# Turning the first two token tiles of a mixture-of-experts stage: the order on the tensor engine, and one wait in the load queue

## The chip, the cores and the metric

The kernel runs on one core of one Trainium2 chip. The metric is the device time of one execution in microseconds: the median before the change is 154.62 us, over three runs that lie between 154.17 and 154.82 us. Beside these stands one execution that was profiled: 153.7 us, of which 151.9 us lie between its first and its last instruction. All times of day in this document ("at 113.04") count from that first instruction.

## The reference

A block of gated cross attention is followed by a gated mixture of eight experts, all in 32 bits. x is 4 x 256 x 128, the context is 4 x 256 x 96, there are 8 heads of 64, and each expert has weights of 128 x 512 and 512 x 128. Cut to what matters:

```
q, k, v = layernorm(x) @ W_q, context @ W_k, context @ W_v      # 8 heads of 64
x = x + tanh(g_xattn) * (softmax(mask(q k^T / 8)) v @ W_o + b_o)
n = layernorm(x)
expert = argmax(softmax(n @ Wr + br))                            # one of 8 for each token
out = 0
for i in range(8):
    h = relu((n * (expert == i)) @ W1[i] + b1[i])
    out = out + h @ W2[i] + b2[i]
x = x + tanh(g_ffn) * out
```

## The kernel before

The program is written out engine by engine; an engine runs its own list in order, and semaphores are the only link between lists. There are 1024 tokens in 8 blocks of 128.

The first part, some 103 us, is attention in 16 steps of one batch and two heads. The second part routes: for each block TensorE makes logits and ranks, VectorE turns them into a row number, and GpSimd sends the block's rows (the residual and the normalised row of each token, and its number: 257 words) to a table `routed` in memory, sorted by expert. Each expert's tokens are filled up to whole tiles of 128, which makes up to 15 tiles. VectorE works out where each tile starts (`tile_row`) and which expert it belongs to (`tile_w1`, `tile_w2`, `sel`).

The third part, which the change touches, goes tile by tile:

- Loading. ScalarE's queue issues tile 0 (line 605), SyncE's queue issues tiles 1 to 14 (lines 336 to 341). Both wait until all rows have been sent (`rows_sent`). Each tile has a semaphore of its own, `tile_loaded[k]`. The tiles have 15 places of their own, so no load waits for a place.
- `turn_xs(k)` (line 1218): TensorE turns the tile's normalised half over, into bank `bank_s1[k % 2]`. It waits for the tile's load.
- `keep_xs(k)` (line 608): ScalarE copies the turned tile to `xsT[:, k % 2]` and raises `xs_kept`.
- `up(k)` (line 1224): TensorE multiplies by the first weights, in two halves, each into a bank of its own (shown as `banks_s` and `bank_pv`). It waits for `xs_kept` and for the copy of the expert's weights, `take_w1(k)` on VectorE. In the trace each 32-bit product stands as two records, so `up` has 8.
- `relu(k)` (line 614): ScalarE adds the bias and clips, half by half, and raises `h_kept` after each half.
- `down(k)` (line 1236): it waits for the first half, reads the place of the second weights into a register (line 1242), adds the constant part of the other experts (line 1244), and multiplies by the second weights (line 1248).
- `finish(k)` (line 936) on VectorE and a scattered store by GpSimd (line 494).

ScalarE's own list at the start of this part is `keep_xs(0)`, `keep_xs(1)`, `relu(0)`, `keep_xs(2)`, `relu(1)`, and on in pairs of `keep_xs(k + 2)` and `relu(k + 1)`:

```
            for k in range(-2, TILES):
                if k + 2 < TILES:
                    keep_xs(k + 2)
                if 0 <= k + 1 < TILES:
                    relu(k + 1)
```

TensorE's list there is `up(k + 1)`, `turn_xs(k + 2)`, `down(k)`, after its own beginning with the first two tiles. Ahead of it stand 21 products that nothing reads (lines 1210 to 1215), while the rows are sent and the tiles come.

Of the kernel before, what the change touches and what calls it, by code (L numbers as in the profile page):

```python
# [34 lines left out]
def gated_xattn_moe(nc, x, ctx, mask, g_xattn, g_ffn, w_q, w_k, w_v, w_o, b_o, w1, b1, w2, b2, w_r, b_r, out):  # L35
# [7 lines left out]
    JB = J // P  # L43
    NB = B * IB
    E, _, F = w1.shape
    FC = F // P
    T = B * S
    TILES = T // P + E - 1
# [14 lines left out]
    with ExitStack() as stack:  # L63
# [6 lines left out]
        def sem(name):  # L70
            return stack.enter_context(nc.semaphore(name))
# [142 lines left out]
        tile_loaded = [sem(f"tile_loaded{k}") for k in range(TILES)]  # L214
# [26 lines left out]

        TAIL = [("rank", last - 1), ("totals",)]
        uses = [("mask",)] + [u for t in range(-LEAD, PAIRS) for _, u in misc_uses(t)] + TAIL
        turn = {u: n for n, u in enumerate(uses)}

# [3 lines left out]
        def emptied(eng, *use):  # L249
            eng.wait_ge(s["misc_emptied"], turn[use] + 1)  # L250
# [20 lines left out]
        def tile_start(eng, k):  # L271
            return eng.value_load(tile_row[0:1, k:k + 1], min_val=0, max_val=ROWS - P)

        def load_tile(eng, k, start):
            eng.dma_start(tile_places[k][:, :], routed[bass.ds(start, P), :]).then_inc(tile_loaded[k], 16)
# [7 lines left out]
        @block.sync  # L283
        def _(sp):
            xg = x.rearrange("b (n p) d -> p (b n) d", p=P)
            sp.dma_start(x_sb[:, 0:4, :], xg[:, 0:4, :]).then_inc(ld_x[0], 16)
            sp.dma_start(wk_sb[:, :], w_k).then_inc(s["ld_wk"], 16)
            sp.wait_ge(s["lines_zeroed"], 1)
            for at in (0, DH):
                sp.dma_start(mask_line_words[at:at + 1, :], mask.rearrange("(a b) j -> a (b j)", a=1))\  # L290
                  .then_inc(s["ld_mask_line"], 16)
            sp.dma_start(mask_words[:, :], mask.rearrange("b (n p) -> (b n) p", p=P // 4)).then_inc(s["ld_mask_rows"], 16)
            sp.dma_start(wv_sb[:, :], w_v).then_inc(s["ld_wv"], 16)
            for g in range(1, G):
                sp.dma_start(x_sb[:, 4 * g:4 * g + 4, :], xg[:, 4 * g:4 * g + 4, :]).then_inc(ld_x[g], 16)
            sp.dma_start(bo_sb[:, :], b_o.partition_broadcast(P)).then_inc(s["ld_bo"], 16)
            sp.dma_start(wo_sb[:, :, :], w_o.rearrange("(h p) d -> p h d", p=P)).then_inc(s["ld_wo"], 16)
            sp.dma_start(wr_sb[:, :], w_r).then_inc(s["ld_wr"], 16)
            sp.dma_start(br_sb[:, :], b_r.partition_broadcast(P)).then_inc(s["ld_br"], 16)
            sp.dma_start(b1_rows[:, :], b1.rearrange("e (c p) -> (e c) p", p=P)).then_inc(s["ld_b1"], 16)  # L300
            sp.dma_start(b2_rows[:, :], b2).then_inc(s["ld_b2"], 16)


            def pad_rows(a, n):

                sp.wait_ge(s["pads_made"], 2)
                sp.dma_start(routed.rearrange("(n p) c -> p n c", p=P)[:, a:a + n, :],
                             pad[:, None, :].broadcast_to([P, n, ROW])).then_inc(s["padded"], 16)

            def load_experts(e, n):  # L310
                w2v = w2_sb[:, :].rearrange("p (e c d) -> p e c d", e=E, c=FC)
                sp.dma_start(w1_sb[:, e:e + n, 0:F], w1.rearrange("e p f -> p e f")[:, e:e + n, :]).then_inc(s["ld_w1"], 16)
                sp.dma_start(w2v[:, e:e + n, :, :], w2.rearrange("e (c p) d -> p e c d", p=P)[:, e:e + n, :, :])\
                  .then_inc(s["ld_w2"], 16)


            for b in range(B):
                for half in range(2):
                    emptied(sp, "max", b, half)
                    half_n = 2 * b + half  # L320
                    if half_n == 0:
                        sp.wait_ge(s["rows_zeroed"], 1)
                    if half_n >= MAX_SLOTS:
                        sp.wait_ge(s["s2_ready"], 2 * (half_n - MAX_SLOTS + 1) * JB)
                    for at in (0, DH):
                        sp.dma_start(neg_rows[at:at + 1, half_n % MAX_SLOTS, :].bitcast(F32),
                                     neg_max[:, half_n, :].bitcast(F32)).then_inc(row_set[half_n], 16)
                    i = 2 * b + half - 1
                    for a in pad_starts[3 * i:3 * i + 3] if i >= 0 else []:
                        pad_rows(a, min(PAD_TILES, ROWS // P - a))  # L330
                    e = W_EXPERTS * (2 * b + half - (2 * B - w_loads))
                    if e >= 0:
                        load_experts(e, min(W_EXPERTS, E - e))


            sp.wait_ge(s["tile_rows_ready"], 1)
            start = tile_start(sp, 1)
            sp.wait_ge(s["rows_sent"], 16 * NB)
            load_tile(sp, 1, start)
            for k in range(2, TILES):  # L340
                load_tile(sp, k, tile_start(sp, k))

        @block.gpsimd
# [607 lines left out]
        def _(pe):  # L951
# [266 lines left out]
            def turn_xs(k):  # L1218
                pe.wait_ge(tile_loaded[k], 16)
                if k >= 2:  # L1220
                    pe.wait_ge(s["xs_kept"], k - 1)
                pe.transpose(bank_s1[k % 2][:, 0:P], tile_places[k][:, D:2 * D], ident[:, :]).then_inc(s["xs_turned"], 1)  # L1222

            def up(k):
                pe.wait_ge(s["xs_kept"], k + 1)
                pe.wait_ge(s["w1_taken"], k + 1)
                if k >= 2:
                    pe.wait_ge(s["h_kept"], 2 * (k - 1))
                for half in range(2):
                    for c in range(FC // 2):  # L1230
                        i = half * FC // 2 + c
                        mm = pe.matmul(h_bank(k, half)[:, c * P:(c + 1) * P], w1_tile[:, k % 2, i * P:(i + 1) * P],  # L1232
                                       xsT[:, k % 2, :], start=True, stop=True)
                    mm.then_inc(s["h_ready"], 1)

            def down(k):
                pe.wait_ge(s["h_kept"], 2 * k + 1)
                if k == 0:
                    pe.wait_ge(s["c_kept"], 1)
                if k >= 2:  # L1240
                    pe.wait_ge(s["y_kept"], k - 1)
                off = pe.value_load(tile_w2[0:1, k:k + 1], min_val=0, max_val=(E - 1) * F)
                dst = y_bank(k)[:, 0:D]
                pe.matmul(dst, sel[:, k:k + 1].broadcast_to([P, P]), c_x[:, :], start=True, stop=False)
                for c in range(FC):
                    if c == FC // 2:
                        pe.wait_ge(s["h_kept"], 2 * k + 2)
                    mm = pe.matmul(dst, hT[:, k % 2, c * P:(c + 1) * P], w2_sb[:, bass.ds(off + c * D, D)],  # L1248
                                   start=False, stop=(c == FC - 1))
                mm.then_inc(s["y_ready"], 1)  # L1250

            pe.wait_ge(s["tile_sel_ready"], 1)
            for k in range(-2, TILES):
                if k == -2:
                    for first_tile in range(2):
                        turn_xs(first_tile)
                if 0 <= k + 1 < TILES:
                    up(k + 1)
                if k + 2 < TILES and k >= 0:
                    turn_xs(k + 2)  # L1260
                if k >= 0:
                    down(k)
# [24 lines left out]
```

## Time and profile before

| what | value |
|---|---|
| median of three runs | 154.62 us (154.17 to 154.82) |
| the profiled execution | 153.7 us, span 151.9 us |
| TensorE busy | 136.2 us (90% of the span) |
| VectorE busy | 89.9 us (59%) |
| ScalarE busy | 75.1 us (49%) |
| GpSimd busy | 65.4 us (43%) |
| mean granted clock of TensorE | 0.976 |
| from the issue of tiles 0 and 1 to the first turn | 110.27 to 113.17 us |
| from the first turn to the last product of the tiles | 113.17 to 146.1 us |

Busy time is a share of the whole span, over stages with different limits. The chain of waits, read back from the last instruction, tells which engine or transfer was the last that each step waited for. PEld is the loading of TensorE's weights, which overlaps its products. SPq and ACTq are the issues of transfers on the queues of SyncE and ScalarE.

### The profile page before, as it was taken

The numbers are of one execution on the slowest core, as the hardware profiler recorded it, in microseconds if no ns is written. First come the engines' busy times: TensorE is split into PE (matmuls) and PEld (weight loads), VectorE is DVE, ScalarE is ACT, GpSimd is POOL, SyncE is SP. The second block draws the span as 40 slices with busy tenths as digits, with TensorE's granted clock in tenths as the row PEclk, the third lists the DMA queues.
The fourth block names the chain that finished last, engine by engine and source line by source line (L and its number), as shares of the span: only waits on it lengthen the run. The fifth ranks groups of instructions, "written<-read, shape, count | busy, mean of one in ns | idle before, by whom it ended". The sixth has DMA issues, their size and how long they took to land.

```text
span 151.9 us, 3521 instructions
## 1 busy us (share of the span) xinstructions
PE 136.2 (90%) x1203; PEld 112.5 (74%) x1203; DVE 89.9 (59%) x236; ACT 75.1 (49%) x185; POOL 65.4 (43%) x86
## 2 busy tenths in 40 slices
PE   5979868989999999999999899796959999999940
PEld 5958657758767877779666577485949999999940
DVE  0596985786658975789784675966711343433210
ACT  1545626667676466673647536201016555665700
POOL 7763003667863313333165333726400444554460
PEclk9999999999999999999999999999599999999995
DMA  4950000693945929669569450111143452000000
GB/s 125 234 151 0 5 1 0 221 289 120 325 103 195 306 74 310 165 165 286 144 195 289 99 184 0 37 39 69 69 121 115 136 137 85 9 25 29 19 0 0
DMA packets 20852, 18.52 MB, mean 122 GB/s; under 512 B 2915, under 2 KB 19088, under 8 KB 20836
## 3 DMA queue, kind: packets, MB, share of 16 engines
q1 hardware_dynamic: 18340, 15.94, 37.1%
q0 software_dynamic: 864, 1.58, 3.2%
q10 hardware_dynamic: 1632, 0.79, 2.1%
q8 instruction: 10, 0.16, 0.4%
q14 instruction: 6, 0.05, 0.1%
HBM read 8.10 MB, written 10.59 MB: 123 GB/s over the span
## 4 chain that ended last, share of the span: by engine, by line
PE 73%; DVE 9%; DMA 9%; issue 3%; ACT 2%; POOL 2%; SPq 0%; ACTq 0%; POOLq 0%
PE bank_pv L1080 9%; PE banks_s L1062 7%; PE banks_s L1232 5%; PE banks_s L1055 4%; PE bank_pv L1232 4%; PE bank_q L1248 4%; PE bank_misc L1248 4%; PE bank_misc L1093 4%; PE bank_pv L1084 4%; DMA wq_sb<-in_L_xattn_W_q_dram 3%; PE banks_s L1020 3%; PE banks_s L1024 3%; DVE maxima L708 2%; PE bank_misc L976 2%; PE bank_q L976 2%
## 5 line engine op out<-in xcount | busy, mean ns | idle before, releaser
L438 POOL TENSOR_TENSOR p_sum<-probs 128x512 f32<-128x512 f32 x16 | 20.7, 1291 | 41.8 <-ACT probs L563 35.9
L563 ACT ACTIVATE probs<-banks_s,mask_bias 128x512 f32<-128x512 f32 x32 | 21.3, 685 | 10.2 <-PE banks_s L1062 10.2
L708 DVE TENSOR_REDUCE maxima<-banks_s 128x4 f32<-128x1024 f32 x16 | 19.6, 1223 | 10.7 <-PE banks_s L1024 10.5
L1080 PE MATMUL bank_pv<-probs,v_sb 128*64 128x256 f32 x128 | 17.3, 392 | 0.0
L494 POOL DMA_INDIRECT out_dram<-a_place,probs x7 | 7.5, 1067 | 16.7 <-DVE a_place L936 16.7
L932 DVE COPY w_tile<-w_sb 128x516 f32 x15 | 6.4, 430 | 13.3 <-issue 7.9
L612 ACT ACTIVATE xsT<-banks_s 128x128 f32<-128x128 f32 x15 | 4.1, 277 | 20.0 <-PE banks_s L1222 20.0
L1080 PEld LDWEIGHTS bank_pv<-probs,v_sb 128*64 128x64 f32 x128 | 7.7, 136 | 4.5 <-ACT probs L563 0.4
L533 ACT ACTIVATE qk_hi<-bank_q 128x512 fp32r<-128x512 f32 x13 | 7.8, 598 | 5.3 <-PE bank_q L978 5.2
L702 DVE TENSOR_TENSOR qk_lo<-bank_q,qk_hi 128x512 fp32r<-128x512 f32 x13 | 8.9, 687 | 2.4 <-ACT qk_hi L533 2.1
L1055 PE MATMUL banks_s<-neg_rows,first_rows 64*128 64x512 f32 x32 | 8.0, 493 | 2.4 <-DVE maxima L708 1.4
L494 POOL DMA_INDIRECT out_dram<-x_sb,rows x7 | 7.3, 1036 | 6.5 <-DVE x_sb L936 6.2
L621 ACT ACTIVATE a_place<-banks_s,w_tile 128x128 f32<-128x128 f32 x30 | 9.3, 366 | 0.9 <-PE banks_s L1232 0.9
L1084 PE MATMUL bank_pv<-p_sum,ones_v 128*64 128x256 f32 x64 | 9.7, 380 | 0.0
L719 DVE SCALAR_TENSOR_TENSOR r_u<-r_t,r 128x256 f32<-128x256 f32 x16 | 9.2, 577 | 0.5
L621 ACT ACTIVATE a_place<-bank_pv,w_tile 128x128 f32<-128x128 f32 x30 | 9.5, 381 | 0.0
L572 ACT ACTIVATE r_ln<-bank_pv 128x256 f32<-128x256 f32 x16 | 6.0, 374 | 7.1 <-PE bank_pv L1084 7.1
L1232 PE MATMUL banks_s<-xsT,w_tile 128*128 128x128 f32 x60 | 9.3, 277 | 0.3 <-ACT xsT L612 0.3
L452 POOL DMA_INDIRECT routed<-rows,slot x8 | 8.2, 1019 | 3.0 <-issue 1.2
L1232 PE MATMUL bank_pv<-xsT,w_tile 128*128 128x128 f32 x60 | 9.2, 275 | 0.0
L1248 PE MATMUL bank_misc<-w_sb,a_place 128*128 x64 | 8.5, 275 | 0.0
L717 DVE TENSOR_TENSOR r_t<-bank_pv,r 128x256 f32<-128x256 f32 x16 | 6.7, 416 | 2.7 <-ACT r L576 2.7
(223 smaller groups left out, 339.4 us busy)
## 6 DMA issues: line engine op xcount, KB each, us to landing
routed<-pad SPq DMA_DIRECT2D x13, 642.5 KB, 6.8
w_sb<-in_L_ffn_W_dram SPq DMA_DIRECT2D x4, 768.0 KB, 6.9
rows<-routed SPq DMA_DIRECT2D x8, 128.5 KB, 2.1
w_sb<-in_L_ffn_W_dram SPq DMA_DIRECT2D x2, 512.0 KB, 5.5
probs<-routed SPq DMA_DIRECT2D x6, 128.5 KB, 2.2
x_sb<-in_x_dram SPq DMA_DIRECT2D x2, 256.0 KB, 4.7
ctx_sb<-in_ctx_dram ACTq DMA_DIRECT2D x2, 192.0 KB, 5.0
wq_sb<-in_L_xattn_W_q_dram ACTq DMA_DIRECT2D x1, 256.0 KB, 4.8
```

The lines of the kernel that those rows point to most:

```text
L438: pool.tensor_tensor(p_sum[:, n % 2, :], probs[:, n % 2, 0, :], probs[:, n % 2, 1, :], ALU.add)\
L494: pool.indirect_dma_start(out=out.rearrange("b n d -> (b n) d"), out_offset=token, in_=y_out(k), in_offset=None, bounds_check=T - 1, oob_i ...
L563: act.activation(probs[:, n % 2, jb, :].rearrange("p (k n) -> p k n", k=2), banks_s2[:, :, jb * S:(jb + 1) * S], ACT.Exp, bias=mask_bias[: ...
L621: ins = act.activation(hT[:, k % 2, i * P:(i + 1) * P], h_bank(k, half)[:, c * P:(c + 1) * P], ACT.Relu, bias=w1_tile[:, k % 2, F + i:F + ...
L708: dve.tensor_reduce(maxima[:, b, 2 * hp:2 * hp + 2, :].rearrange("p h n -> p (h n)"), banks_max(m)[:, :, :].rearrange("p k (n j) -> p (k n ...
L719: dve.scalar_tensor_tensor(out=r_u[:, :], in0=r_t[:, :], scalar=2.0, in1=r0[:, n % 2, :], op0=ALU.subtract, op1=ALU.mult).then_inc(s["newt ...
L1055: pe.matmul(banks_s2[:, k, :], first_rows[HEADS[k], :], neg_rows[HEADS[k], half_n % MAX_SLOTS, None, at:at + S].broadcast_to([DH, JB, S]), ...
L1062: mm = pe.matmul(banks_s2[:, k, jb * S:(jb + 1) * S], w[HEADS[k], slot, S + jb * P:S + (jb + 1) * P], q[HEADS[k], slot, 0:S], start=False, ...
L1080: pe.matmul(dst[DH * k:DH * (k + 1), 0:S], v_sb[:, b % 2, jb, h * DH:(h + 1) * DH], probs[:, n % 2, jb, k * S:(k + 1) * S], start=(jb == 0 ...
L1084: mm = pe.matmul(dst[DH * k:DH * (k + 1), S:2 * S], ones_v[:, :], p_sum[:, n % 2, k * S:(k + 1) * S], start=True, stop=True)
L1232: mm = pe.matmul(h_bank(k, half)[:, c * P:(c + 1) * P], w1_tile[:, k % 2, i * P:(i + 1) * P], xsT[:, k % 2, :], start=True, stop=True)
L1248: mm = pe.matmul(dst, hT[:, k % 2, c * P:(c + 1) * P], w2_sb[:, bass.ds(off + c * D, D)], start=False, stop=(c == FC - 1))
```

## The change

TensorE's list turns tile 1 after `up(0)` and no longer between `turn_xs(0)` and `up(0)`. SyncE's list, which issued tile 2 right behind tile 1, now waits for `tile_loaded[0]` ahead of tile 2, with its start address read before that wait. ScalarE's, VectorE's and GpSimd's lists are the same.

```diff
             start = tile_start(sp, 1)
             sp.wait_ge(s["rows_sent"], 16 * NB)
             load_tile(sp, 1, start)
-            for k in range(2, TILES):
+            start = tile_start(sp, 2)
+            sp.wait_ge(tile_loaded[0], 16)
+            load_tile(sp, 2, start)
+            for k in range(3, TILES):
                 load_tile(sp, k, tile_start(sp, k))
...
             for k in range(-2, TILES):
                 if k == -2:
-                    for first_tile in range(2):
-                        turn_xs(first_tile)
+                    turn_xs(0)
                 if 0 <= k + 1 < TILES:
                     up(k + 1)
-                if k + 2 < TILES and k >= 0:
+                if -1 <= k < TILES - 2:
                     turn_xs(k + 2)
                 if k >= 0:
                     down(k)
```

TensorE's instructions where the tiles begin, before. Line 1222 is a turn, line 1232 a product of `up` (one row here is two records of the trace), line 1242 the register of `down`; the semaphores that an instruction waits for stand in brackets:

```order
L1222 MATMUL banks_s<-ident,probs 128x128 [waits tile_loaded0,tile_sel_ready]
L1222 MATMUL banks_s<-ident,probs 128x128 [waits tile_loaded1]
L1232 MATMUL banks_s<-xsT,w_tile 128x128 [waits w1_taken,xs_kept]
L1232 MATMUL banks_s<-xsT,w_tile 128x128
L1232 MATMUL bank_pv<-xsT,w_tile 128x128 x2
L1232 MATMUL banks_s<-xsT,w_tile 128x128 [waits w1_taken,xs_kept]
L1232 MATMUL banks_s<-xsT,w_tile 128x128
L1232 MATMUL bank_pv<-xsT,w_tile 128x128 x2
L1222 MATMUL banks_s<-ident,probs 128x128 [waits xs_kept,tile_loaded2]
L1242 TENSOR_LOAD tile_w [waits c_kept,h_kept]
```

And the same place now, where every line number of this stretch is three higher:

```order
L1225 MATMUL banks_s<-ident,probs 128x128 [waits tile_loaded0,tile_sel_ready]
L1235 MATMUL banks_s<-xsT,w_tile 128x128 [waits w1_taken,xs_kept]
L1235 MATMUL banks_s<-xsT,w_tile 128x128
L1235 MATMUL bank_pv<-xsT,w_tile 128x128 x2
L1225 MATMUL banks_s<-ident,probs 128x128 [waits tile_loaded1]
L1235 MATMUL banks_s<-xsT,w_tile 128x128 [waits w1_taken,xs_kept]
L1235 MATMUL banks_s<-xsT,w_tile 128x128
L1235 MATMUL bank_pv<-xsT,w_tile 128x128 x2
L1225 MATMUL banks_s<-ident,probs 128x128 [waits xs_kept,tile_loaded2]
L1245 TENSOR_LOAD tile_w [waits c_kept,h_kept]
```

The turn of tile 1 moved from the second row to the fifth: it stands between the products of tile 0 and those of tile 1. Nothing else moved on this engine.

SyncE's list from the issue of tile 1 to that of tile 3, before (line 272 reads a tile's start, line 275 issues its load):

```order
L275 ISA [waits rows_sent]
L275 DMA probs<-routed 128x257
L272 TENSOR_LOAD tile_row
L272 ISA x2
L275 ISA
L275 DMA probs<-routed 128x257
L272 TENSOR_LOAD tile_row
```

And now:

```order
L275 ISA [waits rows_sent]
L275 DMA probs<-routed 128x257
L272 TENSOR_LOAD tile_row
L272 ISA x2
L275 ISA [waits tile_loaded0]
L275 DMA probs<-routed 128x257
L272 TENSOR_LOAD tile_row
```

The one wait is new; all later loads stand behind it in the same order as before.

## Rows read from the trace of the kernel before

**Rows 1.** The page: busy time by engine; granted TensorE clock in 40 slices.
```profile
PE 136.2 (90%) x1203; PEld 112.5 (74%) x1203; DVE 89.9 (59%) x236; ACT 75.1 (49%) x185; POOL 65.4 (43%) x86
...
PEclk9999999999999999999999999999599999999995
```

**Rows 2.** The chain that ended last: start us, us, what.
```profile
107.30 2.81 DMA routed<-rows,slot
...
110.27 2.77 DMA probs<-routed
113.04 0.14 issue
...
116.11 0.48 PE bank_misc L1244 x2
...
147.39 0.98 POOL out_dram L494
```

**Rows 3.** Timeline, 113 to 119 us: start, length, engine, line, count, [idle before].
```profile
113.17 0.41 PE L1222 MATMUL banks_s<-ident,probs 128*128 128x128 f32 x2 [1.30 <-DMA probs<-routed]
113.51 0.45 ACT L612 ACTIVATE xsT<-banks_s 128x128 f32<-128x128 f32 x2 [9.61 <-PE banks_s L1222]
...
113.84 0.71 PE L1232 MATMUL banks_s<-xsT,w_tile 128*128 128x128 f32 x4 [0.26 <-ACT xsT L612]
...
114.59 0.63 ACT L621 ACTIVATE a_place<-banks_s,w_tile 128x128 f32<-128x128 f32 x2 [0.63 <-PE banks_s L1232]
...
114.84 0.61 PE L1232 MATMUL banks_s<-xsT,w_tile 128*128 128x128 f32 x4
...
115.73 0.27 PE L1222 MATMUL banks_s<-ident,probs 128*128 128x128 f32 x1
...
116.10 0.30 PEld L1244 LDWEIGHTS bank_misc<-c_x,sel 128*128 128x128 f32 x2 [0.34 <-issue]
...
117.32 0.61 PE L1232 MATMUL banks_s<-xsT,w_tile 128*128 128x128 f32 x4
...
118.52 0.28 ACT L612 ACTIVATE xsT<-banks_s 128x128 f32<-128x128 f32 x1 [1.17 <-PE banks_s L1222]
...
118.70 0.62 ACT L621 ACTIVATE a_place<-banks_s,w_tile 128x128 f32<-128x128 f32 x2
```

**Rows 4.** Windows: stretch, length, busy of PE, PEld, DVE, ACT, POOL; clock; DMA.
```profile
103.60:106.00 2.40, 1.25 (x11) 0.91 (x10) 1.92 (x12) 0.28 (x1) 1.25 (x2) 1.00 0.28 99
...
107.00:110.40 3.40, 3.40 (x18) 3.40 (x18) 2.30 (x13) 0.00 (x0) 0.96 (x1) 0.51 0.22 77
...
111.90:113.10 1.20, 0.00 (x0) 0.00 (x0) 0.00 (x0) 0.00 (x0) 0.00 (x0) 1.00 0.68 221
...
116.10:144.00 27.90, 27.89 (x250) 27.90 (x251) 10.15 (x26) 17.53 (x68) 12.86 (x12) 1.00 0.24 68
```

**Rows 5.** Transfers issued 110.2 to 110.4 us, with us to landing.
```profile
probs<-routed ACTq DMA_DIRECT2D x1, 128.5 KB, 2.8
probs<-routed SPq DMA_DIRECT2D x1, 128.5 KB, 2.6
```

**Rows 6.** Line 275, all 15 loads: time from issue to landing.
```profile
DMA to landing us min/median/max: 2.0/2.1/2.9
```

**Rows 7.** Queues, 111.2 to 112.4 us: packets, MB, share (q1 SyncE, q10 ScalarE).
```profile
q1 hardware_dynamic: 135, 0.13, 50.2%
q10 hardware_dynamic: 120, 0.12, 30.8%
```

**Rows 8.** Queues, 112.4 to 112.65 us.
```profile
q10 hardware_dynamic: 24, 0.02, 20.6%
q1 hardware_dynamic: 15, 0.01, 12.6%
```

**Rows 9.** SyncE's queue, timeline of its first two tile loads.
```profile
110.28 0.36 SPq L275 DMA_DIRECT2D probs<-routed  x1
...
111.42 0.36 SPq L275 DMA_DIRECT2D probs<-routed  x1
```

## Prediction

> **What bounds the kernel now.** Read the page first: TensorE is busy for 90% of the span [rows 1], which says that the end is likely set there, but not in which stretch the 10% are lost. The chain of waits, read from its end, says where: from 116.11 us it is TensorE alone up to the last tile, then the last stores to 147.39 + 0.98 = 148.4 [rows 2], and the windows confirm that TensorE is busy 27.89 of the 27.90 us from 116.10 to 144.00 [rows 4]. No slack is left in which a later start could be made up: if `down(0)` at 116.11 moves by some amount, so does the end. What lies ahead of it is a chain of single waits, and the change works on this: the last rows are sent (107.30, 2.81 us), tile 0 is loaded (issued at 110.27, landed 2.77 us later at 113.04), and TensorE turns it at 113.17 [rows 2, 3].
>
> In the timeline look at which tile TensorE waits for. Its 1.30 us of idle time end with a load [rows 3]. Two loads are under way: tile 0 took 2.8 us and tile 1 only 2.6 us [rows 5], from issues 0.01 us apart [rows 2, 9]. So tile 1 was there when tile 0 came, and the two turns stand back to back at 113.17. The wait for tile 1, which the change takes out of the way of `up(0)`, ended nothing in this execution.
>
> **The turn that moves, on TensorE.** Ahead of `up(0)` it cost nothing: both turns are done by 113.58, and `up(0)` starts at 113.84 because it waits for ScalarE's copy of tile 0 (start 113.51, 0.28 us long by the lone copy at 118.52, so done at 113.79) [rows 3]. The second turn and TensorE's 0.26 us of idle time both lie inside that copy. Taking the turn away saves 0.00 us.
>
> Behind `up(0)` it costs, because ScalarE's list has not moved: it still makes the copy of tile 1 before `relu(0)`. Step by step, with all durations from rows 3, and tile 0 landing at the same moment:
> - `up(0)` starts at 113.84 as before. The next work starts 114.84 - 113.84 = 1.00 us later, so the turn of tile 1 starts at 114.84, where `up(1)` started.
> - The copy of a lone turn starts 0.31 to 0.34 us after the turn (113.17 to 113.51 is 0.34 with a cold start; the running pattern gives 0.31, since the copy at 118.52 follows a turn at 118.21, the same distance behind `up` as 115.73 is). Take 0.31: copy at 115.15, done at 115.43.
> - `up(1)` follows a copy's end by 113.84 - 113.79 = 0.05, so it starts at 115.48 instead of 114.84: 0.64 later. TensorE is idle meanwhile, where it was not before.
> - `relu(0)` starts 118.70 - 118.52 = 0.18 after the copy starts, so at 115.33 instead of 114.59, and its first half is done 0.62 later, at 115.95 instead of 115.22.
> - `down(0)` waits for that half and then reads its register: its first weight load stood at 116.10, 0.88 after 115.22, with 0.34 us of idle time put down to "issue". Now 115.95 + 0.88 = 116.83.
> - The other thing ahead of `down(0)` is ready by then: `up(1)` at 115.48, a turn of tile 2 some 1.00 later at 116.48, and the slot of 0.11 us that a product takes in the stream (eight of them fill the 0.89 from 114.84 to 115.73) end at 116.59.
>
> So `down(0)` starts at 116.83 instead of 116.10, **0.73 us later**, and the end with it. The bounds of this term: the price is at least 0.64 less 0.34 = 0.30, if the whole idle time at "issue" were slack that the later register read did not use again; and it is at most 0.64 + 0.34 = 0.98, if `up(1)` and the register read were paid one after the other. I take 0.73, as both paths are followed by rows of the same kind.
>
> **The wait on SyncE.** The wait is over when tile 0 lands, at 113.04. From such an event to the issue it took 110.28 - 110.11 = 0.17 us (the rows were sent at 107.30 + 2.81 [rows 2], tile 1 was issued at 110.28 [rows 9]). Tile 2 is then issued at 113.21 instead of 111.42, and with it all of tiles 3 to 14 move back by about 1.8 us, since they stand behind it on this queue. A load takes 2.0 to 2.9 us [rows 6], so tile 2 is there between 115.2 and 116.1. TensorE asks for it at 116.48. That leaves 0.4 us in the worst case, plus the 0.24 until `down(0)` could start anyway. Later tiles gain on it: the first two issues are 1.14 us apart [rows 9], while a tile costs TensorE 2.2 us: 0.89 for `up` (114.84 to 115.73), a slot of 0.11 for a turn, and 1.21 for `down` (116.11 to 117.32) [rows 3]. So the wait costs 0.00.
>
> What can it give? Less traffic beside tile 0. By 112.4 us SyncE's queue had moved 135 packets, and a tile is 120 + 24 = 144, as tile 0 alone on ScalarE's queue shows [rows 7, 8]. So up to 112.4 nothing of tile 2 had moved: what slowed tile 0 was tile 1, which stays. Between 112.4 and 112.65 the last 24 packets of tile 0 shared the engines with 15 of the other queue, 6 of them tile 2's. Those 0.25 us are all that tile 2 took part in. The gain lies between 0 and 2.77 - 2.0 = 0.77 (as if tile 0 then took the shortest time of any load [rows 2, 6]); below zero is excluded, since nothing is added ahead of tile 0's load. I take 0.1, the nearer row being the one in which 6 of 39 packets were tile 2's.
>
> One rule speaks for more. Tile 0's last packets were out by 112.65, yet it counted as landed only at 113.04, 0.39 us later [rows 2, 8]. The Trainium skill (DMA: Bandwidth & Descriptors, section "Queues, rings and completion order") says that the write which raises a load's semaphore lands only after every earlier write of the same DMA engine, of other queues too. By that rule tile 2's first packets could hold up tile 0's semaphore; if all of the 0.39 were theirs, the sum would be +0.24 instead of +0.63. No row splits the 0.39, and the sum does not use it.
>
> **Sum.** 0.00 + 0.73 + 0.00 - 0.10 = +0.63 us. The profiled execution took 153.7, so it would take 154.3. It is 0.9 us under the median of the runs, which I take as the place to start from: 154.62 + 0.6 = **155.2 us**. About 0.5% (0.77 us) is what a measurement of this kernel can tell from no change, so this lies just within it.
>
> **Rivals.**
> - *Tile 0 comes earlier by what tile 2 costs it* (not slower). If tile 0's 2.77 us became 2.0, the gain of 0.77 would pay for the 0.73: 154.6. For it: tile 0 is the slower one of the pair, and 0.39 us pass between its last packets and its landing. Against it: no packet of tile 2 moved before 112.4, and tile 1 is still issued beside it. It decides from a gain of 0.5 us on.
> - *Tile 1 often comes well after tile 0* (faster). Then the old order held `up(0)` back. If tile 1 lands d after tile 0, the old order starts `up(1)` about d + 1.3 us after tile 0 has landed (from 0.13 to the turn, its slot, the way to the products, and 1.00 for `up(0)`), the new one always 2.44 after it (115.48 - 113.04). They break even at d = 1.2, and a gain of 0.77 needs d = 1.9: 153.8. Against it: the loads take 2.0 to 2.9 us [rows 6], so that even the extremes make d = 0.9; here d was -0.2.
> - *The clock falls* (slower by over 0.5%). TensorE's granted clock stood at 0.51 from 107.00 to 110.40, after a stretch (103.60 to 106.00) in which it was busy 1.25 of 2.40 us [rows 4]; that is the lower level, 1.2 of 2.4 GHz. Around the tiles' arrival it is idle for 1.2 us at a granted 1.00, and the change adds about 0.4 us of idle time a little later and takes a turn from between. If this tips it, a stretch at half rate as long as that one (3.4 us) leaves 1.7 us of work over: 155.2 + 1.7 = 156.9. Against it: from 111.90 to 113.10 the clock stayed at 1.00 with nothing done at all, and the added gap is shorter. The Trainium skill (TensorE: Matmul & The Clock Gate, section "Part 1: The HAM clock gate (the "warmup" mystery)") tells that an array with too little to do drops to half its clock; 107.00 agrees.
> - *The load of tile 2 comes too late* (slower): it would have to land later than 116.83 less a turn's slot, 3.5 us after its issue. No load took over 2.9. Each tenth beyond adds a tenth: 155.5 at 3.8.
>
> **Chances.** The forecast's own case 0.74, between 154.8 and 155.7 by its bounds (+0.3 - 0.1 and +0.98 + 0.1); tile 0 earlier 0.14; tile 1 late 0.04; the clock and the late load together 0.08. Of the first case, some 0.20 of the whole lies above +0.77, as its middle is only 0.15 below that and a median of three carries a few tenths. That makes slower 0.20 + 0.08 = 0.28, faster 0.04, same 0.68. For 8 in 10 the range takes in the first two cases with the spread of the runs on either side: 154.2 to 155.9.
>
> **What would show it.** Right: a gap on TensorE of about 0.5 us between the turn of tile 1 and the products of `up(1)`, ended by ScalarE's copy; `relu(0)` 1.5 us after `up(0)` starts instead of 0.75; `down(0)` 3.8 us after tile 0 has landed instead of 3.06; TensorE without gaps from there; tile 0's load within 0.2 us of 2.77. Wrong: `up(1)` without a gap, a load of tile 0 that takes 2.3 us or less, or a wait of TensorE for tile 2 or 3.

## The result and the profile after

Over 22 runs the changed kernel takes 155.19 us (median, 154.06 to 156.80), the kernel before over 22 runs beside it 154.30 us (153.09 to 155.76). The ratio is 1.0057, with a 95% interval of 1.0032 to 1.0083: 0.57% slower, or 0.9 us (0.5 to 1.3). The ratios here and below leave out the runs that count as slow (two of the changed kernel's 22), and the wait alone, below, was profiled in such a run. The profiled execution took 154.67 us with a span of 152.8, against 153.7 and 151.9.

The page of the changed kernel answers to [rows 1]. Busy shares have hardly moved, so it does not tell what happened:

```profile
PE 138.3 (90%) x1203; PEld 114.7 (75%) x1203; DVE 89.9 (59%) x236; ACT 75.0 (49%) x185; POOL 65.2 (43%) x86
...
PEclk9999999999999999999999999998579999999996
```

The timeline does. These lines answer to [rows 3]; line numbers are three higher (1225 is a turn, 1235 a product of `up`, 615 ScalarE's copy, 624 `relu`, 1247 the start of `down`):

```profile
113.41 0.30 PE L1225 MATMUL banks_s<-ident,probs 128*128 128x128 f32 x1
113.75 0.28 ACT L615 ACTIVATE xsT<-banks_s 128x128 f32<-128x128 f32 x1 [9.53 <-PE banks_s L1225]
...
114.08 0.71 PE L1235 MATMUL banks_s<-xsT,w_tile 128*128 128x128 f32 x4 [0.37 <-ACT xsT L615]
...
115.07 0.27 PE L1225 MATMUL banks_s<-ident,probs 128*128 128x128 f32 x1
115.38 0.28 ACT L615 ACTIVATE xsT<-banks_s 128x128 f32<-128x128 f32 x1 [1.36 <-PE banks_s L1225]
115.56 0.62 ACT L624 ACTIVATE a_place<-banks_s,w_tile 128x128 f32<-128x128 f32 x2
...
115.71 0.71 PE L1235 MATMUL banks_s<-xsT,w_tile 128*128 128x128 f32 x4 [0.37 <-ACT xsT L615]
...
117.06 0.30 PEld L1247 LDWEIGHTS bank_misc<-c_x,sel 128*128 128x128 f32 x2 [0.32 <-issue]
```

The turn of tile 1 (115.07) now stands behind `up(0)` (114.08). Behind it comes a gap of 0.37 us that was not there before, ended by ScalarE's copy, and `relu(0)` starts 1.48 us after `up(0)` instead of 0.75. The start of `down(0)`, 117.06, is what everything after it hangs on: from there to 145.00 TensorE is busy 27.90 of 27.90 us, as in [rows 4]:

```profile
117.10:145.00 27.90, 27.90 (x250) 27.90 (x251) 10.14 (x26) 17.51 (x68) 12.81 (x12) 1.00 0.26 72
```

The loads of tiles 0 and 1, which answer to [rows 5], were issued at 110.58:

```profile
probs<-routed ACTq DMA_DIRECT2D x1, 128.5 KB, 2.7
probs<-routed SPq DMA_DIRECT2D x1, 128.5 KB, 2.5
```

To the thousandth, tile 0 was issued at 110.578 and landed 2.697 us later, at 113.275. `down(0)`, at 117.061, starts 3.79 us after that, where it was 116.10 - 113.04 = 3.06: 0.73 us later. The issue itself came 0.3 us later than in the profiled execution of before; nothing ahead of it was changed, and that moment differs from run to run (110.3 to 113.1 in the traces below). The experiments are therefore read by distances: from the landing of tile 0 to `down(0)`, and from the first issue to `down(0)`.

### The profile page after: what moved, and what is told of

It is laid out like the page before. It is cut to its first block, busy times and chain, and to the rows that moved or that the text cites. A ratio compares the mean times of both kernels' runs of the same rounds, so it can differ in the third digit from the quotient of the medians.

```text
span 152.8 us, 3521 instructions
## 1 busy us (share of the span) xinstructions
PE 138.3 (90%) x1203; PEld 114.7 (75%) x1203; DVE 89.9 (59%) x236; ACT 75.0 (49%) x185; POOL 65.2 (43%) x86
## 4 chain that ended last, share of the span: by engine, by line
PE 77%; DVE 9%; DMA 5%; issue 2%; ACT 2%; POOL 1%; SPq 0%; ACTq 0%; POOLq 0%
PE bank_pv L1083 9%; PE banks_s L1065 7%; PE banks_s L1235 5%; PE bank_pv L1235 4%; PE banks_s L1058 4%; PE bank_q L1251 4%; PE bank_misc L1251 4%; PE bank_misc L1096 4%; PE bank_pv L1087 4%; DMA wq_sb<-in_L_xattn_W_q_dram 3%; PE banks_s L1218 3%; PE banks_s L1023 3%; PE banks_s L1027 3%; DVE maxima L711 2%; PE bank_misc L979 2%
## 5 line engine op out<-in xcount | busy, mean ns | idle before, releaser
L1235 PEld LDWEIGHTS banks_s<-xsT,w_tile 128*128 128x128 f32 x60 | 7.9, 192 | 1.2 <-ACT xsT L615 1.2
L958 PE MATMUL banks_s<-ident 128*128 128x128 f32 x40 | 7.0, 358 | 1.8 <-POOL ident L357 1.8
## 6 DMA issues: line engine op xcount, KB each, us to landing
rows<-routed SPq DMA_DIRECT2D x8, 128.5 KB, 2.1
probs<-routed SPq DMA_DIRECT2D x6, 128.5 KB, 2.1
```

## The experiments

Each kernel ran on one chip beside the kernel before. The theory: the moved turn costs 0.7 us, since ScalarE still copies tile 1 ahead of `relu(0)`, and both `up(1)` and `down(0)` wait on that. The first rival: SyncE's wait is what costs.

The distances are taken from the traces to the thousandth and rounded at the end. Line numbers differ from kernel to kernel; the names tell the rows apart: `banks_s<-ident,probs` is a turn, `xsT<-banks_s` its copy, `banks_s<-xsT,w_tile` the first half of `up`, `a_place<-` a half of `relu`, and `bank_misc<-c_x,sel` the start of `down(0)`.

| kernel | ratio to before, 95% interval | tile 0 landed to `down(0)`, us | first issue to `down(0)`, us |
|---|---|---|---|
| before | 1 | 3.06 | 5.83 |
| the change | 1.0057 (1.0032 to 1.0083) | 3.79 | 6.48 |
| the turn alone | 1.0037 (1.0014 to 1.0061) | 3.79 | 6.41 |
| the wait alone | 1.0013 (0.9986 to 1.0040) | 3.20 | 5.92 |
| the turn halfway | 1.0009 (0.9975 to 1.0044) | 3.34 | 6.12 |
| tile 1 copied by VectorE | 1.0031 (0.9995 to 1.0068) | 3.56 | 6.32 |
| relu first on ScalarE | 1.0083 (1.0030 to 1.0136) | 4.02 | 6.76 |
| one queue, old list | 0.9978 (0.9948 to 1.0009) | 3.07 | 5.09 |
| one queue, new list | 1.0017 (0.9979 to 1.0055) | 3.79 | 5.79 |

**The turn alone.** The change without SyncE's wait.

```diff
-            start = tile_start(sp, 2)
-            sp.wait_ge(tile_loaded[0], 16)
-            load_tile(sp, 2, start)
-            for k in range(3, TILES):
+            for k in range(2, TILES):
                 load_tile(sp, k, tile_start(sp, k))
```

> Only the turn of tile 1 moves behind up(0); SyncE issues tile 2 right behind tile 1, as before the change. Theory (the moved turn costs, because ScalarE's list copies tile 1 ahead of relu(0)): 0.7 to 0.8 us slower than before, ratio near 1.005; in the trace a gap of 0.37 us ahead of up(1), and down(0) starts 3.8 us after tile 0 has landed, where it was 3.06; tile 0's load takes about 2.77 us. Rival (SyncE's wait is what costs, since all later loads come 2 us later): no difference from before, 3.06 us.

It is slower: the ratio is 1.0037, and its whole interval lies above 1. The chain of waits gives tile 0's load (start, length, what):

```profile
110.42 2.63 DMA probs<-routed
113.04 0.14 issue
```

and the timeline the same gap and the same start of `down(0)`:

```profile
115.48 0.71 PE L1232 MATMUL banks_s<-xsT,w_tile 128*128 128x128 f32 x4 [0.37 <-ACT xsT L612]
...
116.83 0.30 PEld L1244 LDWEIGHTS bank_misc<-c_x,sel 128*128 128x128 f32 x2 [0.32 <-issue]
```

116.83 - 113.04 = 3.79: the turn alone makes the whole of the 0.73. It also tells that tile 0's load took 2.63 us here with tile 2 issued right behind tile 1.

**The wait alone.** TensorE's list of before, with SyncE's wait.

```diff
+            start = tile_start(sp, 2)
+            sp.wait_ge(tile_loaded[0], 16)
+            load_tile(sp, 2, start)
-            for k in range(2, TILES):
+            for k in range(3, TILES):
                 load_tile(sp, k, tile_start(sp, k))
```

> Only SyncE's wait ahead of tile 2; TensorE turns tiles 0 and 1 back to back, as before the change. Theory: 0.0 to 0.1 us faster than before (ratio 0.9995), down(0) 3.06 us after tile 0 has landed, tile 0's load 0.0 to 0.1 us shorter than 2.77; TensorE never waits for tile 2. Rival (the wait costs): 0.6 to 0.9 us slower, with a wait of TensorE for tile 2 or a later one.

The time cannot be told from before, and the small gain that was expected is not there: the distance to `down(0)` is 0.14 longer, not equal. The chain:

```profile
112.15 2.73 DMA probs<-routed
114.88 0.14 issue
...
117.85 0.24 issue
118.08 0.48 PE bank_misc L1247 x2
```

Where do the 0.14 us come from? Ahead of the register that `down(0)` reads stands a wait for `c_kept`, which was long over. By the line's own rows TensorE's sequencer, the part that takes the instructions off the list, came to it at 114.2 before, and at 117.1 here:

```profile
L1239 PEldq EVENT_SEMAPHORE  x1: 51/51/51, 114.2 to 114.2; - x1
```
```profile
L1242 PEldq EVENT_SEMAPHORE  x1: 51/51/51, 117.1 to 117.1; - x1
```

In its list the wait for tile 2 stands just ahead. Tile 2, issued at 115.04, landed at 117.083, and the sequencer came to the next line at 117.121. In five other traces tile 2 also landed later than the other thing that its turn waits for, and there too the sequencer comes to this line 0.04 us after the landing (with one queue, below, 114.483 and 114.522). So the sequencer, which otherwise runs on while the products are worked off, stood at tile 2, and the register was read later than `relu(0)` allowed: from the end of `relu(0)`'s first half to `down(0)` it is 0.88 us before, 0.89 in the change, and 1.02 here. With the changed list `relu(0)` is later than tile 2, and this costs nothing there. The 0.14 us themselves stand in this one trace.

**The turn halfway.** The changed kernel, with the turn of tile 1 between the two halves of `up(0)`.

```diff
                     mm.then_inc(s["h_ready"], 1)
+                    if k == 0 and half == 0:
+                        turn_xs(1)
...
-                if -1 <= k < TILES - 2:
+                if 0 <= k < TILES - 2:
```

> As the changed kernel, but the turn of tile 1 stands in the middle of up(0), between its two halves. Theory, from the rows of before: turn at 114.39 on that clock, copy done 0.59 later, relu(0) 0.29 later than before, up(1) 0.19 later, so down(0) 0.28 us later than before: 3.34 us after tile 0 has landed, ratio 1.001 to 1.002. Rival (what costs is that TensorE leaves the back to back turns at all, or the wait on SyncE): as the changed kernel, 3.8 us and 1.005.

```profile
115.27 0.62 ACT L624 ACTIVATE a_place<-banks_s,w_tile 128x128 f32<-128x128 f32 x2
...
115.42 0.71 PE L1235 MATMUL banks_s<-xsT,w_tile 128*128 128x128 f32 x4
...
116.77 0.30 PEld L1249 LDWEIGHTS bank_misc<-c_x,sel 128*128 128x128 f32 x2 [0.32 <-issue]
```

Tile 0 landed at 113.43 by the chain, so `down(0)` starts 3.34 us after it, as worked out. The cost follows the place of the turn: 0.00 ahead of `up(0)`, 0.28 in its middle, 0.73 behind it. The rival, by which any step away from the two turns back to back costs the same, is out by this trace; the time, with an interval from 0.9975 to 1.0044, is too coarse to show 0.28 us.

**Two paths behind the turn.** The prediction let two paths lead to `down(0)`: copy, `up(1)`, turn of tile 2; and copy, `relu(0)`, register. Two kernels take them apart. In one VectorE copies tile 1, so that `relu(0)` need not wait:

```diff
-                if k + 2 < TILES:
+                if k + 2 < TILES and k != -1:
                     keep_xs(k + 2)
...
                     dve.tensor_copy(c_x[:, :], bank_q[:, 0:D]).then_inc(s["c_kept"], 1)
+                    dve.wait_ge(s["xs_turned"], 2)
+                    dve.tensor_copy(xsT[:, 1, :], bank_s1[1][:, 0:P]).then_inc(s["xs_kept"], 1)
```

> The changed kernel, but VectorE instead of ScalarE copies tile 1 after its turn, so that relu(0) need not wait for it. Theory (two paths lead to down(0): the copy of tile 1 and then up(1), and the copy ahead of relu(0), which decides at 3.79 us after tile 0 has landed): relu(0) starts 1.55 us after tile 0 has landed as before the change, up(1) still about 2.45, and down(0) follows up(1) and the turn of tile 2 at 3.55 to 3.6: 0.2 us ahead of the changed kernel, still 0.5 behind before; ratio 1.002 to 1.005. Rival (ScalarE's order is the whole cost): down(0) 3.07, ratio 1.000.

```profile
115.85 0.63 ACT L624 ACTIVATE a_place<-banks_s,w_tile 128x128 f32<-128x128 f32 x2 [0.80 <-PE banks_s L1237]
...
116.40 0.29 DVE L951 COPY xsT<-banks_s 128x128 f32<-128x128 f32 x1 [4.13 <-PE banks_s L1227]
116.75 0.52 PEld L1237 LDWEIGHTS banks_s<-xsT,w_tile 128*128 128x128 f32 x4 [0.62 <-DVE xsT L951]
...
117.85 0.30 PEld L1249 LDWEIGHTS bank_misc<-c_x,sel 128*128 128x128 f32 x2
```

With tile 0 landed at 114.30, `relu(0)` starts 1.55 us after it as before the change, `up(1)` 2.45 after it, and `down(0)` 3.56. So the path by `up(1)` alone costs 0.50, and ScalarE's order only the last 0.23. The gap at "issue" ahead of `down(0)` is gone, since the register is read in time.

In the other kernel ScalarE makes `relu(0)` ahead of the copy:

```diff
-                if k + 2 < TILES:
+                if k + 2 < TILES and k != -1:
                     keep_xs(k + 2)
                 if 0 <= k + 1 < TILES:
                     relu(k + 1)
+                if k == -1:
+                    keep_xs(1)
```

> The changed kernel with ScalarE's list turned as well: relu(0) ahead of the copy of tile 1. Theory: relu(0) starts 1.55 us after tile 0 has landed, the copy of tile 1 only behind it, up(1) at 2.9 to 3.05, and down(0) at 4.0 to 4.15: 0.2 to 0.4 us slower than the changed kernel, ratio 1.006 to 1.008. Rival (the copy ahead of relu(0) is what costs, so turning ScalarE's list cures it): down(0) 3.07 to 3.3, ratio 1.000 to 1.001.

```profile
117.94 0.63 ACT L624 ACTIVATE a_place<-bank_pv,w_tile 128x128 f32<-128x128 f32 x2
118.44 0.29 ACT L615 ACTIVATE xsT<-banks_s 128x128 f32<-128x128 f32 x1
...
118.79 0.71 PE L1237 MATMUL banks_s<-xsT,w_tile 128*128 128x128 f32 x4 [0.84 <-ACT xsT L615]
...
119.90 0.30 PEld L1249 LDWEIGHTS bank_misc<-c_x,sel 128*128 128x128 f32 x2
```

Tile 0 landed at 115.88, `down(0)` comes 4.02 us after it, and the gap ahead of `up(1)` grows from 0.37 to 0.84 us. By the distance, turning ScalarE's list makes it worse (3.79 to 4.02 us; the intervals of the two times overlap): either engine's order leaves tile 1's copy on the path as soon as its turn stands behind `up(0)`.

**One queue for tiles 0 and 1, with the old list and the new.** This asks what stretches tile 0's load, and what the new list is worth where tile 0 does come first.

```diff
-            start = tile_start(sp, 1)
+            starts = [tile_start(sp, k) for k in range(2)]
             sp.wait_ge(s["rows_sent"], 16 * NB)
-            load_tile(sp, 1, start)
+            for k in range(2):
+                load_tile(sp, k, starts[k])
...
-            act.wait_ge(s["tile_rows_ready"], 1)
-            start = tile_start(act, 0)
-            act.wait_ge(s["rows_sent"], 16 * NB)
-            load_tile(act, 0, start)
```

> The kernel before, except that SyncE issues tile 0 and then tile 1 on its own queue, both starts read ahead of the wait; ScalarE issues none. TensorE turns both back to back, as before the change. Theory (what stretches tile 0's load is tile 1 beside it, and packets of one queue go in order): tile 0 lands about 2.0 to 2.2 us after its issue, tile 1 about 0.6 us after tile 0; up(0) follows tile 1 by 0.27 us, so it starts 0.4 to 0.6 us earlier than before: ratio 0.996 to 0.997. Rival (each load takes its time whoever runs beside it, or one queue is slower than two): tile 0 takes 2.6 to 2.8 us and tile 1 lands later than before, 0.2 to 0.5 us slower.

Tile 0, issued at 110.72, and tile 1, 0.56 us later, took:

```profile
probs<-routed SPq DMA_DIRECT2D x1, 128.5 KB, 2.0
```
```profile
probs<-routed SPq DMA_DIRECT2D x1, 128.5 KB, 2.1
```

against 2.8 and 2.6 on two queues [rows 5]. The timeline:

```profile
112.88 0.30 PE L1218 MATMUL banks_s<-ident,probs 128*128 128x128 f32 x1 [0.73 <-DMA probs<-routed]
...
113.39 0.33 PE L1218 MATMUL banks_s<-ident,probs 128*128 128x128 f32 x1 [0.21 <-DMA probs<-routed]
...
113.56 0.70 PE L1228 MATMUL banks_s<-xsT,w_tile 128*128 128x128 f32 x4
...
115.81 0.30 PEld L1240 LDWEIGHTS bank_misc<-c_x,sel 128*128 128x128 f32 x2 [0.34 <-issue]
```

Tile 1 lands 0.6 us after tile 0. `up(0)` starts at 113.56, when tile 1 has been turned and tile 0 copied, and `down(0)` starts 5.09 us after the first issue instead of 5.83. So tile 0 took longer with tile 1 beside it than with tile 1 behind it. Tile 0 has changed its queue as well, and no run took that apart; but tile 1, on SyncE's queue in both kernels, fell from 2.58 to 2.07 us, too.

Part of the gain is lost ahead of the loads. SyncE now reads both starts (line 272) one after the other, and the chain of waits to the first issue goes through the second of these reads and no longer through the last rows:

```profile
109.98 0.29 SPq L272
...
110.30 0.15 SPq L272
...
110.72 0.36 SPq L275
```

By the trace the last rows were there at 110.36, so the issue came 0.36 us after them instead of 0.17. Counted from the rows, `down(0)` comes after 5.46 us instead of 5.99: 0.54 us are gained, and not 0.74. The time, 0.9978, shows 0.3 us, with an interval that reaches over 1. It was run once more:

> The one queue with the old list once more, since its first interval (0.9948 to 1.0009) reaches over 1. Theory: up(0) starts 2.83 us after the first issue instead of 3.57, so down(0) 5.1 us after it instead of 5.84, and the ratio is 0.995 to 0.998. Rival (the gain is hidden in most executions by the products that nothing reads, which end as late as 2.8 us after the issue): ratio 0.998 to 1.001.

The second run gives 0.9977 (0.9949 to 1.0004), with `down(0)` 5.22 us after the first issue (tile 0 took 2.16 us), and the issue 0.27 us after the rows: 0.50 us gained from there. The two agree on 0.3 to 0.4 us; each interval by itself just reaches over 1, so that it beats both kernels is likely and not settled. In this trace TensorE had nothing to do for 2.49 us ahead of tile 0's turn, and its granted clock stayed at 1.00:

```profile
112.77 0.68 PE L1218 MATMUL banks_s<-ident,probs 128*128 128x128 f32 x2 [2.49 <-DMA probs<-routed]
```

With the new list on the same loads:

> The loads of the run with one queue (SyncE issues tiles 0 and 1), with TensorE's list as in the changed kernel: tile 1 is turned after up(0). Here tile 0 does come alone, 0.6 us ahead of tile 1. Theory: up(0) starts 0.81 us after tile 0 has landed, as with the old list on one queue, since the copy of tile 0 takes that long anyway, and down(0) starts 3.79 us after tile 0 has landed instead of 3.07; 0.7 us slower than the one queue with the old list, so ratio 0.999 to 1.002 against before. Rival (the new list needs a tile 0 that comes first, and then pays): down(0) 3.07 or earlier, ratio 0.994 to 0.996.

```profile
114.22 0.71 PE L1228 MATMUL banks_s<-xsT,w_tile 128*128 128x128 f32 x4 [0.37 <-ACT xsT L608]
...
117.21 0.30 PEld L1240 LDWEIGHTS bank_misc<-c_x,sel 128*128 128x128 f32 x2 [0.32 <-issue]
```

Tile 0 landed at 113.42. `up(0)` starts 0.80 us after it, and 0.82 with the old list, since the turn and ScalarE's copy take that long; a tile 1 that comes 0.6 us behind costs the old list 0.02 us. `down(0)` is 3.79 after it, and the gain of the one queue is spent: 5.79 from the issue, as before the change. The rival, that the new list pays once tile 0 comes alone, is out for a tile 1 that follows by 0.6 us.

**A tile 1 that is really late.** Tile 2 is issued ahead of tile 1, for both lists.

```diff
+            start = tile_start(sp, 0)
             sp.wait_ge(s["rows_sent"], 16 * NB)
-            load_tile(sp, 1, start)
-            for k in range(2, TILES):
+            load_tile(sp, 0, start)
+            for k in (2, 1, *range(3, TILES)):
                 load_tile(sp, k, tile_start(sp, k))
```

> Tile 1 is made late: SyncE issues tile 0, tile 2 and then tile 1, so that tile 1 lands about 2.3 us after tile 0. TensorE's list is the old one. Theory: up(0) starts 0.21 us after tile 1 has landed, down(0) 2.48 us after it, 4.8 us after tile 0; about 1.0 us slower than before, ratio 1.006.

> The same late tile 1, with TensorE's list of the changed kernel. Theory by the path (up(1) starts 0.77 us after tile 1 has landed, and relu(0) waits for the copy of tile 1): down(0) 2.12 us after tile 1 has landed, so 0.36 us ahead of the old list with the same late tile, ratio 1.003 to 1.005. Rival (the prediction's own arithmetic, by which the new list always starts up(1) 2.44 us after tile 0 has landed): down(0) 3.8 us after tile 0, 1.0 us ahead of the old list, ratio 0.999.

The old list takes 1.0079 (1.0047 to 1.0111) of the time before, the new 1.0047 (1.0010 to 1.0084): here the new list is ahead, though the two intervals overlap. In the new list's timeline tile 1, issued at 113.21 and landed 2.0 us later, is turned at 115.27, and the path runs as worked out from there, 2.1 us to `down(0)`:

```profile
115.27 0.33 PE L1217 MATMUL banks_s<-ident,probs 128*128 128x128 f32 x1
...
115.97 0.52 PEld L1227 LDWEIGHTS banks_s<-xsT,w_tile 128*128 128x128 f32 x4 [0.56 <-ACT xsT L607]
...
117.32 0.18 PEld L1239 LDWEIGHTS bank_misc<-c_x,sel 128*128 128x128 f32 x1 [0.32 <-issue]
```

That is 4.3 us after tile 0 landed (issued at 110.91, landed at 112.99), and not the 3.8 of the prediction's rival. In the old list's run something else came in. The windows (stretch, length, busy of PE and the others, clock, DMA):

```profile
112.30:115.00 2.70, 0.30 (x1) 0.14 (x1) 0.00 (x0) 0.28 (x1) 0.00 (x0) 1.00 0.34 101
115.00:118.40 3.40, 3.36 (x16) 3.36 (x17) 0.00 (x0) 1.53 (x5) 0.00 (x0) 0.51 0.38 116
```

TensorE had done 0.30 us of work in 2.70 us, and the granted clock fell to its lower level just as tile 1 came, at 115.00. `down(0)` starts 3.6 us after that instead of the 2.48 expected:

```profile
118.60 0.30 PEld L1239 LDWEIGHTS bank_misc<-c_x,sel 128*128 128x128 f32 x2
```

So the two lists cannot be compared by these two traces at one clock, and the difference of their ratios, 0.0032 or 0.5 us, mixes the order with the clock. What the old list's path takes at a granted 1.00 stands in the traces of the next two experiments, where TensorE also waits for tile 1 last: `down(0)` starts 2.38 us after tile 1 has landed (112.978 to 115.358, and 114.155 to 116.531), and not the 2.48 expected. Against the new list's 2.10 the order alone is worth 0.28 us there.

**Less to load at first.** The one queue with the old list; of tiles 0 and 1 the half that is turned and the token numbers come first, the rest behind tile 2.

```diff
             for k in range(2):
-                load_tile(sp, k, starts[k])
+                sp.dma_start(tile_places[k][:, D:ROW], routed[bass.ds(starts[k], P), D:ROW]).then_inc(tile_loaded[k], 16)
+            load_tile(sp, 2, tile_start(sp, 2))
+            for k in range(2):
+                sp.dma_start(tile_places[k][:, 0:D], routed[bass.ds(starts[k], P), 0:D]).then_inc(s["rest_loaded"], 16)
```

> As the run with one queue and the old list, but of tiles 0 and 1 only the half that is turned (and the token numbers, 516 bytes of each row) is loaded first; the residual halves follow behind tile 2, and VectorE waits for them ahead of the first finish. Theory (a load's time is that of moving its bytes, about 0.7 us of the 2.0): tile 0 lands 1.65 us after its issue, tile 1 0.55 us later, up(0) starts 2.4 to 2.5 us after the issue instead of 2.84, ratio 0.993 to 0.996 against before. Rival (a load's time hangs on its count of rows, not on their length): tile 0 takes 2.0 us as with whole rows, ratio 0.997 to 0.999, no better than the one queue alone.

A miss. Tile 0 (issued at 110.36) and tile 1 (at 110.92) took

```profile
probs<-routed SPq DMA_DIRECT2D x1, 64.5 KB, 1.8
```
```profile
probs<-routed SPq DMA_DIRECT2D x1, 64.5 KB, 2.1
```

so half the bytes saved 0.2 us on the first and nothing on the second, and `up(0)`, at 113.19, waits for the second: 2.83 us after the issue, as with whole rows. The ratio is 0.9982 (0.9942 to 1.0021).

**Fewer idle products.** The one queue with the old list and KEEP_WARM at 12 instead of 14, so 18 products instead of 21 that nothing reads.

```diff
-    KEEP_WARM = 14
+    KEEP_WARM = 12
```

> The one queue with the old list, and 18 instead of 21 products that nothing reads ahead of the tiles. Theory (where the lower clock lasts long, these products end after tile 0 has landed and hide part of what one queue gains): they end at least 0.4 us earlier, always before tile 0 lands, so the whole 0.6 to 0.7 us shows: ratio 0.994 to 0.996. Rival (the idle time that this leaves brings the clock down, as in the run with the late tile): some executions 1.0 us or more slower, ratio 0.999 to 1.004.

The ratio, 0.9986 (0.9937 to 1.0034), does not tell the two apart. The expectation that these products always end before tile 0 lands failed at once: in the profiled execution the last of them ran until 113.76, tile 0 was there at 113.42, and `down(0)` started 5.17 us after the first issue. They held the turn of tile 0 up by 0.01 us, so that this trace does not show them hiding anything.

## Why the prediction was right, and where not

- *TensorE without slack behind `down(0)`.* Right: 27.90 of 27.90 us busy from 117.10, and a delay ahead of it came out at the end.
- *The moved turn saves nothing ahead of `up(0)`.* Right: `up(0)` starts 0.80 us after tile 0 has landed with either list.
- *It costs 0.73 behind it.* Right: 0.73 in the change and 0.73 with the turn alone. The steps came out one by one: the gap, `relu(0)` 1.48 us after `up(0)` (1.49 forecast), the register read as the last that is waited for. Both bounds (0.30 and 0.98) were wider than needed; the run with VectorE's copy shows that the two paths end 0.23 apart, where the prediction's rows gave 0.24.
- *SyncE's wait costs 0.00.* Right for the changed list, whose `down(0)` comes 3.79 us after tile 0 with the wait and without it. With the old list it costs 0.14 us, which the prediction did not look for: it asked when TensorE's array wants tile 2, and not when its sequencer comes to that wait.
- *The wait gives 0.10.* This step failed. Tile 0's load took 2.70, 2.73, 2.78, 2.76 and 2.74 us in the five traces with the wait, and 2.77 and 2.63 in the two without it. Nothing is left of a gain, and the term should have been 0.00. The Trainium skill's rule (DMA: Bandwidth & Descriptors, section "Queues, rings and completion order") is that the write which raises a load's semaphore lands only after every earlier write of the same DMA engine, of other queues too. By that rule a gain of up to 0.39 was possible. With tile 2 out of the way tile 0 lands no sooner: in the changed kernel no packet moves from 112.90 until it lands at 113.275, and its last packet, at 112.88, is still 0.39 us ahead of that. So here those 0.39 us were not tile 2's.
- *The sum.* Without the failed term it is +0.73; forecast +0.6, measured +0.9 (0.5 to 1.3). That the time forecast, 155.2, meets the median of 155.19 is partly luck: over 22 runs the kernel before has 154.30, 0.3 less than the three runs the prediction started from. The most likely of the three outcomes was put at "within 0.5%"; the ratio's middle lies just outside, its interval on both sides.
- *The rival of an early tile 0.* It did not come. The prediction's own argument against it, that tile 1 slowed tile 0 and stays beside it, fits the runs with one queue, where tile 0 takes 2.0 to 2.2 us with tile 1 behind it.
- *The rival of a late tile 1.* Its arithmetic was wrong. It let `up(1)` start 2.44 us after tile 0 whatever tile 1 does; but `up(1)` needs tile 1's own turn and copy, 0.7 to 0.8 us after it lands. By the steps of the path, of which the run with the new list confirmed its own (2.12 forecast, 2.1 measured), the gain for a late tile ends at 2.48 - 2.12 = 0.36 us; with the 2.38 measured for the old list it is 0.28.
- *The rival of the clock.* Not in the change, but in the run with the late tile and the old list: the granted clock fell to 0.51. The Trainium skill (TensorE: Matmul & The Clock Gate, section "Part 1: The HAM clock gate (the "warmup" mystery)") says that an array with too little to do is put on half its clock. This trace agrees, after 0.30 us of work in 2.70; in the second run of the one queue 2.49 us without any work went by and the clock stayed at 1.00.

## What to carry to other kernels

Before work is moved behind other work so that this may start sooner, look whether it lay in a shadow: two turns in one stretch of ScalarE's copy cost nothing, and one turn behind the products put a whole trip through another engine on the path, 0.7 us of it. Follow the list of the engine that answers, too, because what it does in order for the moved step also holds up what it did after it. When two transfers slow each other, ask which of them is needed first, and try them on one queue in that order. Here that brought the first one 0.6 to 0.7 us forward; reading one more address ahead of it took 0.1 to 0.2 us back, and the time shows a likely 0.3.

## What the runs showed of the hardware

Two loads of 128.5 KB issued together on two queues took 2.4 to 2.8 us each (seven traces). On one queue, 0.55 us apart, each took 2.0 to 2.2 (four traces), and the second was there 2.6 to 2.8 us after the first issue, against 2.4 to 2.6 with two queues. With half of each row (64.5 KB, as many rows) they took 1.8 and 2.1. A register's wait that stands behind another wait in TensorE's list was reached only after that one was over, 0.04 us after tile 2 had landed, in six traces. And the lower clock ahead of the tiles is not the same from run to run: in the profiled execution of before it stood at 0.51 from 107.00 to 110.40 [rows 4], in that of the changed kernel, with the same work ahead of the tiles, from 105.70 to 112.40:

```profile
105.70:112.40 6.70, 6.29 (x33) 6.22 (x33) 4.32 (x23) 0.00 (x0) 1.92 (x2) 0.50 0.27 86
```

The products that nothing reads then end 1.6 us later (113.45 instead of 111.88), about when tile 0 lands. Where it lands sooner they can hold it up: in the run with the late tile and the new list its turn starts at 113.53, 0.54 us after it has landed, and not the usual 0.14. In the four traces with tiles 0 and 1 on one queue they held it up by 0.01 us at most. So what the one queue's time does not show of the 0.6 to 0.7 us between the issue and `down(0)` went in part to the later issue (0.1 to 0.2 us); the rest, some 0.2 us, is within the intervals, and its cause stays open.
